# Down products of the two mixed windows: column tiles of TensorE with the weights moving, and a transpose behind them

### Which function is being tuned?

```python
h = jnp.einsum('bsh,bhk->bsk', hidden_states, W_down[role]) + b_down[role][:, None, :]
h = jax.nn.gelu(h, approximate=False)
u = jnp.einsum('bsk,bkh->bsh', h, W_up[role]) + b_up[role][:, None, :]
y = hidden_states + u
yn = (y - mean) * jax.lax.rsqrt(var + LN_EPS)
return yn * gamma[role][:, None, :] + beta[role][:, None, :]
```

### What was edited?

For windows 4 and 5 the operands of the down product change places. The window's transposed rows, 32 columns of a quarter, are now the stationary operand of a column tile, and the role's 128 columns of weights move through it. The result is rows by hidden features, in bank 5, quarter by quarter on the partitions. The loop over the feature halves is outside, the quarters inside, so that calls in a row go to different tiles. ScalarE copies this to a new tile `hidden_rows` (it takes space from the tile `unused`), TensorE turns it with a transpose into the same bank (a new kind of use of the bank, M), and then the four Gelu activations run as before. The copy stands in ScalarE's `after`, the transpose in TensorE's `half` ahead of the other transposes, and the four Gelus in ScalarE's `half`. The up product now waits for the emptying that belongs to M. The other windows' down products keep their operands.

```diff
-        sb("unused", [P, 1792])
+        hidden_rows = sb("hidden_rows", [P, KD])
+        sb("unused", [P, 1792 - KD])
...
+                                       [("M", *d) for d in downs(wave, spot) if d[0] in MIXED] +
...
             def after(wave, spot):
                 for w, layer in downs(wave, spot):
-                    b, n = bank_of("D", w), order["D", w, layer]
+                    b = bank_of("D", w)
                     act.wait_ge(filled[b], use["D", w, layer] + 1)
+                    if w in MIXED:
+                        if order["M", w, layer]:
+                            read_by = next(m[1:] for m, n in order.items() if m[0] == "M" and n == order["M", w, layer] - 1)
+                            act.wait_ge(filled[b], use["M", *read_by] + 1)
+                        act.activation(hidden_rows[:, :], bank[b][:, 0:KD], ACT.Copy).then_inc(emptied[b], 1)
+                        continue
...
+            def half(wave, spot):
+                for w, layer in downs(wave, spot):
                     if w in MIXED:
+                        b, n = bank_of("M", w), order["D", w, layer]
+                        act.wait_ge(filled[b], use["M", w, layer] + 1)
+                        if n >= 2:
+                            act.wait_ge(filled[6], use["U", *items[n - 2][1:]] + 1)
                         for q in range(WIN):
                             ins = act.activation(window_h[:, n % 2, quarter(q)], bank[b][:, quarter(q)], ACT.Gelu,
                                                  bias=batch_w(w, layer, q)[:, 2 * V:AW])
...
+                        ins.then_inc(emptied[b], 1)
...
-                    pe.wait_ge(emptied[b], use["D", w, layer] + 1)
+                    pe.wait_ge(emptied[b], use["M" if w in MIXED else "D", w, layer] + 1)
...
+                        if w in MIXED:
+                            for q in range(WIN):
+                                ins = pe.matmul(bank[b][quarter(q), 0:KD], rows[:, quarter(q)], batch_w(w, layer, q)[:, down],
+                                                start=(vb == 0), stop=(vb == VB - 1))
...
             def half(wave, spot):
+                for w, layer in downs(wave, spot):
+                    if w in MIXED:
+                        b = bank_of("M", w)
+                        pe.wait_ge(emptied[b], use["M", w, layer])
+                        pe.transpose(bank[b][:, 0:P], hidden_rows[:, :], ident[:, :]).then_inc(filled[b], 1)
```

More of the change, by code:

```diff
@@ L342, in bank_of @@
         def bank_of(kind, w):
-            return {"U": 6, "T": 7, "S": 6 if w < SLOTS else 4, "D": 7 if w < SLOTS else 5}[kind]
+            return {"U": 6, "T": 7, "S": 6 if w < SLOTS else 4, "D": 7 if w < SLOTS else 5, "M": 7 if w < SLOTS else 5}[kind]
         use, order = {}, {}
         used = {b: 0 for b in filled}
-        kinds = {k: 0 for k in "UDST"}
+        kinds = {k: 0 for k in "UDMST"}
         for wave in WAVES:
@@ L671, in after @@
                 for w, layer in downs(wave, spot):
-                    b, n = bank_of("D", w), order["D", w, layer]
+                    b = bank_of("D", w)
                     act.wait_ge(filled[b], use["D", w, layer] + 1)
-                    if n >= 2:
-                        read_by = items[n - 2][1:]
-                        act.wait_ge(filled[6], use["U", *read_by] + 1)
+                    if w in MIXED:
[4 more added lines that the diff above has]
+                        continue
+                    n = order["D", w, layer]
+                    if n >= 2:
+                        act.wait_ge(filled[6], use["U", *items[n - 2][1:]] + 1)
+                    act.activation(window_h[:, n % 2, :], bank[b][:, 0:P], ACT.Gelu,
+                                   bias=window_w(w, layer)[:, 2 * V:AW]).then_inc(emptied[b], 1)
+            def half(wave, spot):
+                for w, layer in downs(wave, spot):
                     if w in MIXED:
+                        b, n = bank_of("M", w), order["D", w, layer]
+                        act.wait_ge(filled[b], use["M", w, layer] + 1)
+                        if n >= 2:
+                            act.wait_ge(filled[6], use["U", *items[n - 2][1:]] + 1)
                         for q in range(WIN):
@@ L1156, in after @@
                         pe.wait_ge(emptied[b], use["D", w, layer])
[L1157 to L1163, removed]
+                    for vb in range(VB):
+                        rows = (xT[:, vb, columns(w)] if layer == 0
+                                else window_xT[:, order["T", w, layer] % 2, vb, :])
+                        down = slice(vb * KD, (vb + 1) * KD)
+                        if w in MIXED:
+                            for q in range(WIN):
+                                ins = pe.matmul(bank[b][quarter(q), 0:KD], rows[:, quarter(q)], batch_w(w, layer, q)[:, down],
+                                                start=(vb == 0), stop=(vb == VB - 1))
+                        else:
+                            ins = pe.matmul(bank[b][:, 0:P], window_w(w, layer)[:, down], rows,
                                             start=(vb == 0), stop=(vb == VB - 1))
```

### What did one profiled run look like?

The page is one execution under the profiler, slowest core; times in us unless marked ns, Lnnn a source line. Parts: engine busy times, 40 slices in busy tenths (PEclk is TensorE's granted clock), DMA queues, the critical chain, the costliest instruction groups (busy, mean ns, idle before and its releaser), DMA issues.

```text
span 395.7 us, 6424 instructions
## 1 busy us (share of the span) xinstructions
PE 354.2 (90%) x2190; PEld 284.5 (72%) x2190; DVE 201.6 (51%) x516; ACT 165.3 (42%) x327; POOL 69.0 (17%) x97
## 2 busy tenths in 40 slices
PE   1897899999999898999989999999798997999770
PEld 1645588677876675788767876787698997989650
DVE  5443364420343646444374644644768676655652
ACT  1454675333643463443333433333344443544220
POOL 1701300000030010002130110112322035101313
PEclk9999999999999999999999999999999999999997
DMA  6479990391010311231567850632655255367000
GB/s 207 141 266 257 100 153 3 74 189 32 2 53 0 106 57 53 55 106 28 163 185 186 252 175 7 182 80 81 168 149 164 72 169 159 69 218 245 30 0 27
DMA packets 30370, 46.13 MB, mean 117 GB/s; under 512 B 4794, under 2 KB 14979, under 8 KB 30339
## 3 DMA queue, kind: packets, MB, share of 16 engines
q1 hardware_dynamic: 28642, 41.54, 39.9%
q0 software_dynamic: 1536, 4.20, 3.6%
q10 hardware_dynamic: 160, 0.00, 0.0%
HBM read 43.61 MB, written 4.48 MB: 122 GB/s over the span
## 4 chain that ended last, share of the span: by engine, by line
PE 67%; DVE 14%; ACT 7%; POOL 5%; issue 4%; DMA 2%; DVEq 0%; POOLq 0%; ACTq 0%
PE bank L279 9%; PE bank L281 8%; PE bank L280 8%; PE bank L1125 6%; PE bank L1130 6%; PE bank L1126 6%; PE bank L1163 5%; PE bank L1042 4%; PE bank L1065 4%; PE bank L1145 2%; ACT h_full L660 2%; ACT h_hi L664 2%; DVE h_lo L854 2%; POOL rstd L586 2%; PE bank L1058 1%
## 5 line engine op out<-in xcount | busy, mean ns | idle before, releaser
L660 ACT ACTIVATE h_full<-bank,bias 128x512 f32<-128x512 f32 (+1 forms) x80 | 48.1, 601 | 124.4 <-PE bank L281 115.0
L854 DVE TENSOR_TENSOR h_lo<-h_full,h_hi 128x512 fp32r<-128x512 f32 (+1 forms) x80 | 46.5, 584 | 68.2 <-ACT h_hi L664 66.9
L586 POOL TENSOR_TENSOR rstd<-var_eps,minus_half 128x1 f32<-128x1 f32 x42 | 30.0, 714 | 189.8 <-DVE var_eps L913 189.6
L664 ACT ACTIVATE h_hi<-h_full 128x512 fp32r<-128x512 f32 (+1 forms) x80 | 43.7, 546 | 2.5
L903 DVE TENSOR_TENSOR window_y<-bank,window_x 128x256 f32<-128x256 f32 x42 | 17.8, 423 | 46.7 <-PE bank L1145 32.4
L1125 PE MATMUL bank<-h_hi,c_hi 128*128 128x512 f32 (+1 forms) x80 | 30.8, 394 | 4.9 <-DVE cms L875 4.8
L1125 PE MATMUL bank<-h_hi,m_hi 128*128 128x512 f32 (+1 forms) x80 | 31.4, 402 | 1.1 <-ACT h_hi L664 0.9
L279 PE MATMUL bank<-at_hi,c_hi 128*128 128x512 f32 (+1 forms) x80 | 29.6, 370 | 1.2 <-DVE at_lo L845 1.2
L279 PE MATMUL bank<-at_hi,m_hi 128*128 128x512 f32 (+1 forms) x80 | 29.6, 370 | 0.0
L559 POOL DMA_INDIRECT xr<-in_x,row_idx x16 | 15.8, 988 | 77.1 <-PE bank L1058 65.9
L281 PE MATMUL bank<-at_lo,c_hi 128*128 128x512 f32 (+1 forms) x80 | 27.8, 348 | 0.0
(11 more groups left out here) (174 smaller groups left out, 720.0 us busy)
## 6 DMA issues: line engine op xcount, KB each, us to landing
adapter_w<-packed_w SPq DMA_DIRECT2D x48, 256.5 KB, 3.6
adapter_rows<-packed_rows SPq DMA_DIRECT2D x36, 256.0 KB, 3.5
mixed_w<-packed_w SPq DMA_DIRECT2D x12, 256.5 KB, 4.2
stage<-in_L_cond_mW SPq DMA_DIRECT2D x6, 512.0 KB, 6.5
stage<-in_L_cond_cW SPq DMA_DIRECT2D x4, 512.0 KB, 5.8
last_w<-packed_w SPq DMA_DIRECT2D x2, 769.5 KB, 5.1
up_bias<-in_L_cond_b_up SPq DMA_DIRECT2D x12, 128.0 KB, 4.8
adapter_rows<-packed_rows SPq DMA_DIRECT2D x24, 64.0 KB, 2.9
```

The lines of the kernel that those rows point to most:

```text
L586: pool.tensor_tensor(slot.rstd[:, :], slot.var[:, :], minus_half[:, :], ALU.pow)\
L660: act.activation(h_full[:, n % 2, rows], bank[n % 2][:, rows], ACT.Gelu, bias=bias[:, b:b + 1])\
L664: act.activation(h_hi[:, n % 2, rows], h_full[:, n % 2, rows], ACT.Copy).then_inc(h_hi_ready, 1)
L854: dve.tensor_tensor(h_lo[:, n % 2, rows], h_full[:, n % 2, rows], h_hi[:, n % 2, rows].bitcast(F32), ALU.subtract).then_inc(h_lo_ready, 1)
```

### How fast was the old version?

| | |
|---|---|
| three timed executions | 398.12, 399.08, 401.91 us, median 399.08 us |
| the profiled execution, device time | 397.44 us |
| its span, first to last instruction | 395.7 us |
| PE busy | 354.2 us (90%) |
| PEld busy | 284.5 us (72%) |
| DVE busy | 201.6 us (51%) |
| ACT busy | 165.3 us (42%) |
| POOL busy | 69.0 us (17%) |

### Did it help?

The kernel now needs 1.8% less time.

Ten executions of the changed kernel have a median of 393.62 us (391.26 to 397.3), ten of the kernel before 400.54 us (397.62 to 403.52). The ratio is 0.9815, with a 95% interval of 0.9759 to 0.9872: faster by 1.3 to 2.4%. The ratio leaves out executions over 1.5% longer than the fastest of their kernel, so it is not the ratio of the two medians (0.983). The profiled execution took 391.40 us, 6.0 less than the 397.44 before, and its span is 389.5 us, 6.2 less. The forecast was 392.8, from the median 399.08 of three executions of the kernel before.

What follows compares the result with a forecast made beforehand. TensorE was taken as the bound: 11.28 us removed, less 4.29 for new down products and 0.66 for transposes, saves 6.3, taking the 399.08 us median to 392.8. The 8-in-10 range was 390.2 to 397.0 us.

Steps and rivals of the forecast that it cites:

- The bound: TensorE, 90% busy over the span and practically always busy in the two stretches holding the six mixed down products.
- What was removed: Six old-form mixed down products, priced by 128x128 weight loads, and delays of the next D steps: 11.28 us.
- What was added: On TensorE, six new-form down products, 0.76 us behind an H step, 0.67 behind an up product: 4.29 us.
- the round: Four tiles side by side, each moving 128 columns: 0.12 us, bounds 0.11 and 0.24; four rounds a product.
- the entry: TensorE's change from full array to tiles ahead of a down product behind an H step: 0.09 us.
- The cover: TensorE work hiding ScalarE's new copies and waiting Gelus: 0.5 us to spare at spot 0 for the copy, 0.7 for Gelus.
- the two stretches: Sign of being right: 204.9 to 237.3 and 243.3 to 277.5 us about 3 us shorter each, PE still full.
- A round that costs the same whatever it moves: First rival, new down products: a four-tile round costs 0.24 us regardless of columns; saving 3.4, time 395.7 us; chance 0.12.
- A wait in place of the one removed: Second rival: TensorE waits at the transpose for the copy or the up product for Gelus; 3 us lost, 395.8; chance 0.08.
- Tiles that work one after another: Third rival, new down products: each load and product takes its turn, 23.2 us against 11.28; time 411 us; chance 0.05.
- VectorE holding the spots: Fourth rival: VectorE's 4.14 us grows to 4.6, four dense spots give back 0.3 each; time 394.0 us; chance 0.05.
- Changes of mode that cost nothing: Fifth rival: array-to-tile changes are covered, a down product costs 0.44 us; saving 8.0, time 391.1 us; chance 0.05.

Runs made afterwards that it cites:

- e4: Kernel before, each old-form call moving all 128 window columns instead of its quarter's 32: first mixed down to last mixed up product 65.39 us against 65.45, ratio 0.9899.
- e7: Changed kernel without the copy and the transpose, Gelus reading the product directly: stretch 0.66 us shorter than the changed kernel's, ratio to the kernel before 0.9886.
- e1: Changed kernel with the mixed down product's loops exchanged, quarters outside and feature halves inside: stretch 0.18 us longer than the changed kernel's, ratio to before 0.9801.
- e6: Changed kernel with eight additional ScalarE copies ahead of the one the transpose waits for: stretch 3.97 us longer than the changed kernel's, ratio to before 0.9982.
- e9: Changed kernel with quarters outside and all four quarters in one 32-column tile, four ScalarE copies: stretch 7.77 us longer than the changed kernel's, ratio to before 1.0098.
- e8: Changed kernel without copy and transpose and without the mixed down products' second feature half: stretch 1.97 us shorter than the changed kernel's, ratio to before 0.9865.
- e3: Changed kernel with each mixed down product made again between the new transpose and the others: stretch 4.44 us longer than the changed kernel's, ratio to before 0.9878.
- e5: Changed kernel with one additional ScalarE copy ahead of the one the transpose waits for: stretch equal to the changed kernel's (0.00 us), ratio to before 0.9872.

### Why was the prediction right, and where its terms were off?

**The bound.** TensorE was full in both stretches before and is after. What was taken from it arrived: 6.50 us in the stretch, 6.42 by the chain, against a sum of 6.3. The terms as measured, 11.28 - 4.26 - 0.66, make 6.36.

**What was removed**, 11.28 us: right, and e4 shows the reason, the weights and not the columns.

**What was added.** The bare down products were put at 0.76 and 0.67 us with their exits, 4.29 together. Measured are 0.58 + 0.20 and 0.44 + 0.20, so 3 x 0.78 + 3 x 0.64 = 4.26. Two terms inside were mis-sized against one another: the round, 0.12 in the prediction, is 0.107, so the lower bound would have been the better reading of the 0.24 for 256 columns; and the entry, taken as 0.57 - 2 x 0.24 = 0.09, is 0.14. The exit of 0.19 is 0.20. The transposes are 0.11 each, by the chain and by e7.

**The order of the calls** was no term of the prediction, but in my reading of the change the quarters had to be inside for the tiles to overlap. That is wrong: e1.

**The cover.** The prediction left 0.5 us at spot 0, somewhat less for PE's fetching ahead, and costed copies and Gelus at nothing. They cost nothing, but by e6 the cover is 0.35 us there and 0.78 at the others. A copy takes 0.26 us, not the 0.35 of the Gelu that stood for it.

**The signs.** Some of the signs that the prediction named did not come as named. It looked for 0.6 to 0.8 us at line 1175 and the chain has 0.58 and 0.44, because the exit stands in the chain with the next product, the first of the D step (0.43 instead of 0.23). It had the two stretches about 3 us shorter each; they are 4.26 and 2.15 us shorter, as the first holds four of the six products. VectorE's h_lo, a sign of being wrong, is named with 0.4 us, but so it was before.

**The rivals.** A round that costs the same whatever it moves: no, 0.107 for 128 columns beside 0.24 for 256. A wait in place of the one removed: not without eight more copies. Tiles that work one after another: e9 makes them do so, and the gain is lost, but with its loads hidden a product costs 1.87 and not the 3.5 that I had put for that rival. VectorE holding the spots: e8 says no, by waits that are the same. Changes of mode that cost nothing: e3 says no.

What stays open is a version faster than the changed one. The candidates that I see, fewer entries and exits by putting mixed products of two windows next to one another, need another order of the windows' spots; this wasn't tried.

### What carries over to other kernels?

When a product moves few columns against full weights, read the time of one instruction against one that moves more: if they agree, the weights are the price, and column tiles with the operands exchanged divide it by about the number of tiles that work at once (here 1.70 by four, to 0.44). Count an entry and an exit for each visit to the tiles, 0.3 us together here, and put visits next to one another. A turn of the result through ScalarE and TensorE costs only its transpose as long as another step of TensorE's lies between the copy and the transpose; measure that cover by making the copy late, as the gap in the trace shows about 0.1 us too much here.

### What I had not expected of the hardware

TensorE runs instructions of different column tiles out of the order of the program (e1: instructions with `mixed_w`, which are the ninth to the last of 16, start 0.02 us behind the first, while a tile's own instructions are 0.11 apart). The Trainium skill, in "TensorE: Matmul & The Clock Gate", Step-by-step: what each phase is for, says that the products stay in program order and only weight loads are pulled ahead; for products in different column tiles the trace of e1 shows otherwise, and the trace decides.

The scatter of whole executions can be seen in TensorE's clock. In e5 the granted clock is 0.50, the lower of the two levels, between 209 and 212 us, behind a place at which PE stood idle twice (1.19 us and 0.41) for VectorE; in the profiled execution of the changed kernel the same two waits, of the same length, stand there, and the clock stays at 1.00. Busy time by microsecond in e5, columns as in the earlier trace rows:

```profile
208.00:209.00 1.00, 0.66 (x2) 0.57 (x3) 0.89 (x2) 0.00 (x0) 0.51 (x1) 0.77 1.01 324
209.00:210.00 1.00, 1.00 (x3) 0.78 (x3) 0.00 (x0) 0.00 (x0) 0.80 (x1) 0.50 0.75 185
210.00:211.00 1.00, 1.00 (x4) 0.74 (x3) 0.00 (x0) 0.00 (x0) 0.00 (x0) 0.50 0.76 213
211.00:212.00 1.00, 1.00 (x7) 0.35 (x9) 0.00 (x0) 0.00 (x0) 0.00 (x0) 0.53 0.68 137
```

The chain of e1 shows a product of an H step in such a piece at 0.43 us (210.96, line 282), beside 0.23 after it. Over whole executions of the changed kernel the mean clock falls from 0.993 to 0.976 while the span grows by 5.3 to 6.4 us; 0.017 of 390 us is 6.6, an estimate of what the lower clock costs there if TensorE is the bound wherever it falls. This is the reason why the stretch, and not the span, was compared.
